# Idle TensorE products at three places of an eight-layer hybrid kernel

### What does this kernel compute?

```python
x = x + _L0_attn_a_ref(_layernorm(x), ...)   # 16 heads of 16, with gates
x = x + _L0_ffn_ref(_layernorm(x), ...)      # ternary weights
x = x + _L0_attn_b_ref(_layernorm(x), ...)   # gated delta rule, 6 heads
x = x + _L0_ffn_ref(_layernorm(x), ...)
x = x + _L1_attn_a_ref(_layernorm(x), ...)   # 16 heads of 16
x = x + _L1_ffn_ref(_layernorm(x), ...)      # 8 experts, top 2, LoRA
x = x + _L1_attn_b_ref(_layernorm(x), ...)   # latent, rotary, causal
x = x + _L1_ffn_ref(_layernorm(x), ...)

# plain attention, without its gates
scores = jnp.einsum('bhqd,bhkd->bhqk', q, k) / math.sqrt(hd)
attn = jax.nn.softmax(scores, axis=-1)
out = jnp.einsum('bhqk,bhkd->bhqd', attn, v)
# latent attention: the values come from the latents
ckv = x @ Wkvd
v = (ckv @ Wvu).reshape(b, t, H, HD).transpose(0, 2, 1, 3)
# gated delta rule, one token
S = S * jnp.exp(gt)[..., None, None]
pred = jnp.einsum('bhk,bhkv->bhv', kt, S)
delta = (vt - pred) * bt[..., None]
S = S + jnp.einsum('bhk,bhv->bhkv', kt, delta)
```

### Which lines change?

Four idle products behind steps 8, 9, 11 and 12 of the maxima that run ahead, in both plain attentions; nine in place of five behind the transpose of the delta's sums; none, one and two ahead of the delta's first three transposes, in place of one ahead of the third; two ahead of the latent values.

```diff
@@ class Prep of the plain attention @@
                 def pe_between(pe, m):
                     if m < 2 * NH2 * KT:
                         Prep.project(pe, 2 + m // (NH2 * KT), m // KT % NH2, m % KT)
+                    elif m in (8, 9, 11, 12):
+                        pe.matmul(psum[:, 7, :], ident[:], XNT[:, 0, 0:HALF], start=True, stop=True)
@@ gated delta, block of the chain @@
                             pe.transpose(psum[0:NT * GH, 2, 0:P], G[:].rearrange("p t h -> p (t h)"), ident[:]
                                          ).then_inc(gt_in, 1)
-                            keep_busy(pe, 7, 5)
+                            keep_busy(pe, 7, 9)
@@ gated delta, block of the transposes @@
                         for n in range(EACH):
-                            if n == 2:
-                                keep_busy(pe, 2, 1)
+                            keep_busy(pe, 2, n)
                             turn(n)
@@ latent attention, Prep.pe_first @@
                         return
+                    for _ in range(2):
+                        pe.matmul(psum[:, 7, :], ident[:], XNT[:, 0, 0:HALF], start=True, stop=True)
                     pe.wait_ge(f_kept, 4)
                     pe.wait_ge(loaded, 16)
```

### What does the profiler show before the change?

The page is one execution under the profiler, slowest core; times in us unless marked ns, Lnnn a source line. Parts: engine busy times, 40 slices in busy tenths (PEclk is TensorE's granted clock), DMA queues, the critical chain, the costliest instruction groups (busy, mean ns, idle before and its releaser), DMA issues. The chain is left out here.

```text
span 1463.1 us, 32896 instructions
## 1 busy us (share of the span) xinstructions
PE 1355.8 (93%) x13709; PEld 751.9 (51%) x13717; DVE 894.1 (61%) x2146; ACT 694.7 (47%) x1038; POOL 278.5 (19%) x343
## 2 busy tenths in 40 slices
PE   7999997989679988989999989998999999989999
PEld 3355554465346774653555564446345555555436
DVE  3899993757485356739999735433555555525431
ACT  5587786636473225535777842111444444442110
POOL 4322522001420000043000000111443333210110
PEclk9999999999788898999999989999899999998999
DMA  3322300000300000022222030001200000000000
GB/s 85 71 35 64 71 6 19 16 2 0 116 1 4 16 1 15 1 45 42 44 35 35 2 115 0 1 0 26 39 17 15 17 13 14 9 1 1 1 0 29
DMA packets 33958, 37.49 MB, mean 26 GB/s; under 512 B 9153, under 2 KB 24626, under 8 KB 33810
## 3 DMA queue, kind: packets, MB, share of 16 engines
q1 hardware_dynamic: 33810, 35.39, 11.0%
HBM read 18.43 MB, written 1.07 MB: 13 GB/s over the span
## 5 line engine op out<-in xcount | busy, mean ns | idle before, releaser
L604 DVE TENSOR_REDUCE row_max_pieces<-psum 128x1 f32<-128x512 f32 (+3 forms) x672 | 406.9, 646 | 114.8 <-PE psum L498 112.3
L705 ACT ACTIVATE probs<-psum 128x1024 f32<-128x1024 f32 (+7 forms) x384 | 343.8, 900 | 212.0 <-PE psum L498 211.5
L552 PE MATMUL psum<-probs,v_ones 128*32 128x256 f32 (+1 forms) x2688 | 239.3, 377 | 8.7 <-POOL probs L487 4.3
L498 PE MATMUL psum<-q_all,k_head 97*32 97x512 f32 (+3 forms) x1536 | 190.6, 488 | 0.0
L498 PE MATMUL psum<-k_stack,q_stack 96*32 96x512 bf16 x2048 | 161.7, 385 | 5.8 <-DVE row_max_pieces L604 3.5
L498 PE MATMUL psum<-q_stack,k_stack 97*32 97x512 bf16 x2048 | 160.3, 384 | 0.0
L552 PEld LDWEIGHTS psum<-probs,v_ones 128*32 128x32 f32 x2688 | 88.3, 109 | 85.0 <-POOL probs L487 21.3
L498 PEld LDWEIGHTS psum<-k_stack,q_stack 96*32 96x32 bf16 x2048 | 57.9, 96 | 72.4 <-DVE row_max_pieces L604 20.9
L498 PE MATMUL psum<-k_head_bf,q_all_bf 80*32 80x512 bf16 (+3 forms) x768 | 93.6, 331 | 1.3 <-DVE row_max_pieces L606 0.6
L498 PEld LDWEIGHTS psum<-q_all,k_head 97*32 97x32 f32 x1536 | 78.9, 109 | 29.5 <-issue 3.9
L498 PEld LDWEIGHTS psum<-q_stack,k_stack 97*32 97x32 bf16 x2048 | 59.2, 97 | 50.9 <-ACT probs L705 3.9
(11 more groups left out here) (361 smaller groups left out, 2094.2 us busy)
## 6 DMA issues: line engine op xcount, KB each, us to landing
q_stack<-arena SPq DMA_DIRECT2D x32, 96.0 KB, 2.7
k_stack<-arena SPq DMA_DIRECT2D x32, 96.0 KB, 2.7
arena<-gd_g_sums SPq DMA_DIRECT2D x6, 512.0 KB, 6.1
q_stack<-arena SPq DMA_DIRECT2D x32, 64.0 KB, 2.3
k_stack<-arena SPq DMA_DIRECT2D x32, 64.0 KB, 2.3
x_tokens<-in_x SPq DMA_DIRECT2D x4, 256.0 KB, 3.4
k_stack<-arena SPq DMA_DIRECT2D x32, 32.0 KB, 2.3
q_stack<-arena SPq DMA_DIRECT2D x32, 32.0 KB, 2.1
```

The costliest lines, as they stand in the source:

```text
L498: last = pe.matmul(o[j:j + 32], by[:, j:j + 32], rows, **flags)
L552: last = pe.matmul(psum[32 * g:32 * g + VW, PVB, a - g * D:D], V[:, c, h, :], pr[:, n % PB, a:(g + 1) * D], start=(c == 0), stop=(c == (2 ...
L604: last = dve.reduce_max(mx[:, h % 2, qt, i:i + 1], o[:, 0:plain], AX.X)
L705: act.activation(pr[:, n % PB, q_from(c):], psum[:, 2 * (n % 2):2 * (n % 2) + 2, :].rearrange("p a n -> p (a n)")[:, q_from(c):], ACT.Exp, ...
```

### What were the times without the change?

| | us |
|---|---|
| median of 3 runs | 1465.06 |
| lowest, highest | 1460.25, 1485.56 |
| the profiled execution | 1464.62 |
| its span | 1463.1 |
| TensorE busy | 1355.8 (93%) |
| VectorE busy | 894.1 (61%) |
| ScalarE busy | 694.7 (47%) |
| mean granted TensorE clock | 0.952 of full |

### What did the forecast say?

Where the change acts, TensorE's instruction stream was taken as mostly the path, with gains only by its clock. From 1465 us, 3 (latent), 1 and 0.5 (plain attentions) and 0 (delta) came off: 1460.5 us, range 1454 to 1468 us.

### Did it help?

Run time stayed within half a per cent, down by 0.32%.

| | before | after |
|---|---|---|
| median | 1463.74 us (20 runs) | 1458.01 us (20 runs) |
| lowest, highest | 1457.61, 1488.17 | 1454.76, 1461.62 |
| profiled execution, its span | 1464.62, 1463.1 | 1459.62, 1458.1 |
| TensorE busy | 1355.8 | 1357.4 |
| mean granted clock | 0.952 | 0.960 |

The ratio is 0.9968, 95% interval [0.9958, 0.9978]: 4.7 us less. It is faster, clear of the noise, by far less than 2%.

What follows compares the result with a forecast made beforehand.

Steps and rivals of the forecast that it cites:

- The latent values: Latent attention: two products fill the wait, value products fall from 7.19 to about 3.6 us; 3 us counted as saved.
- How long a product lasts: Wherever products were added: one idle product lasts about 0.55 us at full clock, twice that at half.
- The plain attentions: Second: four products cost 0.6 us, the kept clock saves about 1.7, net 1 us saved; first: 0.5 us saved.
- The delta rule: Gated delta: four products free in a 4.79 us wait; two between transposes paid back by transposes at full clock; net 0.
- The sum: Whole kernel: 1465 - 3 - 1 - 0.5 = 1460.5 us.

### Why was the prediction right on the whole, and where its steps missed?

It forecast 1460.5 us, 4.5 us less, from filling idle stretches of TensorE so that its clock stays at 2.4 GHz. Measured were 4.7 us less (ratio 0.9968). The main cause: two idle products inside a wait of 2.05 us ahead of the latent values kept the granted clock at 1.00, where before it stood at half for 13.6 us. From the rotary keys to the first transposed row maxima the latent attention took 28.04 us in place of 33.30. With these two products alone the kernel was 3.7 us faster (ratio 0.9975) and that stretch took the same 28.04 us.

- **The latent values, predicted -3 us.** The mechanism was right and the size too small: -5.26 us. The value products went from 7.19 to 3.72 us as said, a new wait of 1.05 us for a cast on ScalarE, which the prediction did not have, took some back, and the row maxima that run ahead behind them gained 2.90 us. The term was set at 3 us, under half of what it listed, "since the dip may only move"; in the latent attention it did not move. What did come was 1.04 us given back some 260 us later, in the last expert layer, where the half-clock stretch grew from 10.2 to 13.6 us. It did so in each of the four experiments that shortened the low stretch of the latent attention and in neither of the two that left it alone; what links the two places is open.
- **How long a product lasts, predicted 0.55 us.** This step was wrong, and it stands under every term. A row "1.12 us, x2" of the trace before was read as two products; it is one product with two records: 16 products added 32 matmuls to the page (13,709 to 13,741). One takes 1.06 us at full clock, from its start to the start of what follows. In the waits the error did no harm: two filled 2.0 us of the latent wait rather than 1.1, and four fitted into a wait of 4.79 us in the delta rule. In the attentions it did.
- **The plain attentions, predicted -1 and -0.5 us.** This step failed by its price. A product was to cost under 0.2 us beyond the idle time of its step; it cost 0.41 us (a step of 1.60 us in place of 1.19), 1.6 us for four. The clock gave back 2.1 us in the second attention and 1.0 us in the first, net -0.42 and +0.61 us. With these products alone no change of the kernel's time could be told (ratio 0.9999 [0.9985, 1.0014]).
- **The delta rule, predicted 0.** The total held: +0.08 us in the stretch, and ratio 0.9986 [0.9956, 1.0015] with this part alone. The four products ended well inside a wait that something else ends. The price of the two between the transposes was set at 1.1 us at full clock and 1.9 us at half, but 1.88 us is one product at half. They came to 1.0 us because the one that stood there before, at half clock, got faster too; the transposes at full clock gave back 0.9 us.
- **The sum.** Two misses cancelled: 2.3 us too little at the latent values, 1.7 us too much in the attentions. The last layer's +1.04 and an unexplained -1.05 us in untouched places nearly cancelled too, so the closeness of the total is partly luck.

The reason that I gave ahead of the experiments was half too strong. I held that only filling the idle time counts. With the two products moved behind the wait the kernel was still faster than before (ratio 0.998; with the rest of the change 0.9985), as the low stretch was then 3.4 us long. With one product ahead of the wait and 1.00 us left idle, the time was that of the whole change (0.9966). Why the value products of before, which kept TensorE busy at 2.00 of 2.00 us, did not bring the clock back for 13.6 us while two idle products did in 3.4 was not tried and stays open.

The two levels agree with the Trainium skill, page "TensorE: Matmul & The Clock Gate", section "What's actually happening", which knows an idle rate of half and a busy rate of full; the windows here show 0.50 and 1.00. The same section says that the monitor runs on its own and is not reset when a kernel starts. That fits a low stretch in the last layer that changed its length when the work before it ended earlier, and a wait of 0.93 us in the first attention behind which the clock fell in three traces of eight, but no run here shifted the work alone to prove it.

### What carries over to other kernels?

Put idle products where TensorE waits for something that does not depend on it, and look for the stretch behind that wait that runs at half clock: in this kernel one product in a wait of 2.05 us was worth as much as two, and nothing of it was paid. Read the clock in more than one trace, as a wait of the same length can leave it up in one and bring it down in another. Before placing them inside a loop, take the duration of one from the records of an existing one, counting records per product, and set it against the idle time of a step; 1.06 us in a step with 0.4 us of idle time is paid for with all that the clock gives. Then check later stretches for low clock, since part of a gain can be given back far away.

### What did the runs show of the hardware?

- The length of a wait alone did not foretell the fall. In the latent attention idle 1.00 and 1.05 us left the clock at 1.00, and idle 2.05 us brought it to half as work resumed. In the second attention before the change many gaps of 0.20 us, with TensorE busy about two thirds of the time, ended in 6.7 us at half (0.79 over 16 us):

```profile
666.00:682.00 16.00, 14.11 (x156) 4.97 (x158) 14.24 (x27) 8.71 (x9) 11.23 (x11) 0.79 0.16 26
```

- Nor did the length tell it for short waits. At the start of the first attention TensorE idles 0.93 us in every trace. In five of the eight, that of before among them, the clock stayed at 1.00 behind it; in three it fell about 0.7 us after work had resumed (0.53 from 38 to 40 us in the second fence's trace), stood at half for 3.4 us, and the stretch took 1.6 or 1.7 us longer. The code up to there is the same. Rows of before and, in the second fence, of the kernel with one latent product:

```profile
38.74 0.61 PE L498 MATMUL psum<-k_stack,q_stack 96*32 96x512 bf16 x8 [0.93 <-ACT v_ones L847]
39.29 1.13 PE L788 MATMUL psum<-xn_features,arena 128*128 128x512 f32 x2
```

```profile
37.43 0.61 PE L498 MATMUL psum<-k_stack,q_stack 96*32 96x512 bf16 x8 [0.93 <-ACT v_ones L849]
37.98 1.96 PE L788 MATMUL psum<-xn_features,arena 128*128 128x512 f32 x2
```

- How long it stays low depended on what followed the same wait of 2.05 us: 13.6 us with the value products and the run-ahead, 3.4 us with two idle products first.
- A busy TensorE is not a TensorE at full clock: all of the low stretch in the latent attention but its first tenths of a microsecond shows it busy, so a gap in the busy time marks where to look and the loss lies behind it.
